# Grouped circular convolution: the first group's taps loaded ready-made, the other groups' lanes made between convolutions

**Profiler page.** How to read it: one execution, slowest core, us unless ns; L and a number is a source line. 1 busy time by engine, 2 the same in 40 slices (tenths; PEclk the granted TensorE clock), 3 DMA queues, 4 the chain that set the end, 5 groups by cost and what they waited for, 6 DMA issues and landing times.

```text
span 130.8 us, 1261 instructions; the slowest of 8 cores (127.1 to 130.8 us)
## 1 busy us (share of the span) xinstructions
PE 100.7 (77%) x284; PEld 76.2 (58%) x284; DVE 96.7 (74%) x227; ACT 70.2 (54%) x122; POOL 74.5 (57%) x142
## 2 busy tenths in 40 slices
PE   0039991699979479999999999999999999990000
PEld 0024351598866235787886888878877888870000
DVE  0005788699998767999979999989799999872000
ACT  3105934169269696693599996993980380010000
POOL 0000016569979695878976999996997760030000
PEclk9999999999995555999999999999999999999555
DMA  4999999999999999998889999999999999999731
GB/s 113 270 293 331 308 362 339 345 345 338 332 339 335 309 276 399 322 378 339 214 286 421 359 326 270 332 335 388 412 336 345 322 299 326 299 316 306 229 125 64
DMA packets 4947, 40.48 MB, mean 310 GB/s; under 512 B 716, under 2 KB 828, under 8 KB 1564
## 3 DMA queue, kind: packets, MB, share of 16 engines
q1 hardware_dynamic: 3328, 27.53, 61.4%
q10 hardware_dynamic: 1612, 12.88, 31.8%
HBM read 21.13 MB, written 19.27 MB: 309 GB/s over the span
## 4 chain that ended last, share of the span: by engine, by line
PE 63%; DMA 16%; issue 4%; POOL 3%; DVE 3%; ACT 2%; ACTq 0%; POOLq 0%
PE conv L664 53%; DMA xt<-x_wide 10%; PE conv L632 7%; DMA xn<-shifted_taps 6%; DVE st L477 2%; PE p_mean L638 1%; ACT taps L578 1%; PE p_var L647 1%; POOL xn L436 1%; DVE xt L513 1%; POOL xt L443 1%; PE p_var L646 1%; ACTq L598 0%; POOL dev L411 0%; ACT kept L587 0%
## 5 line engine op out<-in xcount | busy, mean ns | idle before, releaser
L664 PE MATMUL conv<-xn,taps 112*112 112x448 f32 (+1 forms) x216 | 86.3, 553 | 4.4 <-ACT kept L587 3.4
L664 PEld LDWEIGHTS conv<-xn,taps 112*112 112x112 f32 x216 | 64.0, 316 | 18.7 <-ACT kept L587 5.2
L477 DVE BATCH_NORM_STATS2 st<-xt 112x6 f32<-112x336 f32 x128 | 55.6, 494 | 4.6 <-DMA xt<-x_wide 3.4
L443 POOL TENSOR_TENSOR xt<-xt,kept 112x448 f32<-112x448 f32 (+1 forms) x47 | 42.9, 935 | 11.5 <-ACT kept L587 10.0
L571 ACT ACTIVATE xn<-xt,shift,rstd 112x672 f32<-112x672 f32 x43 | 39.0, 947 | 7.3 <-POOL shift L426 6.3
L513 DVE SCALAR_TENSOR_TENSOR xt<-conv,bias_and_sides,xt 112x448 f32<-112x448 f32 (+1 forms) x61 | 38.8, 659 | 2.4 <-PE conv L664 1.4
L587 ACT ACTIVATE kept<-conv,bias_and_sides 112x448 f32<-112x448 f32 (+1 forms) x47 | 24.3, 551 | 11.7 <-PE conv L664 11.1
L436 POOL TENSOR_SCALAR xn<-xt,rstd,shift 112x672 f32<-112x672 f32 x19 | 17.0, 902 | 0.5
L632 PE MATMUL conv<-xn 56*112 56x384 f32 x14 | 9.6, 861 | 8.7 <-DMA xn<-shifted_taps 8.7
L409 POOL TENSOR_TENSOR dev<-st,nmean 112x32 f32<-112x32 f32 (+1 forms) x9 | 2.2, 239 | 19.4 <-ACT nmean L557 19.4
L578 ACT ACTIVATE taps<-conv,bias_and_sides 112x384 f32<-112x384 f32 x12 | 6.1, 585 | 9.2 <-DMA bias_and_sides<-columns 7.6
(11 more groups left out here) (21 smaller groups left out, 22.8 us busy)
## 6 DMA issues: line engine op xcount, KB each, us to landing
out<-xt SPq DMA_DIRECT2D x15, 1176.0 KB, 13.3
xt<-x_rest ACTq DMA_DIRECT2D x6, 1176.0 KB, 16.7
xt<-x_wide SPq DMA_DIRECT2D x4, 1344.0 KB, 20.3
xt<-x_wide ACTq DMA_DIRECT2D x4, 1344.0 KB, 11.9
xt<-x_wide SPq DMA_DIRECT2D x4, 672.0 KB, 8.8
out<-xt SPq DMA_DIRECT2D x1, 784.0 KB, 7.4
out<-xt SPq DMA_DIRECT2D x1, 392.0 KB, 11.7
xn<-shifted_taps ACTq DMA_DIRECT2D x1, 84.0 KB
```

The lines of the kernel that those rows point to most:

```text
L443: nc.gpsimd.tensor_tensor(cell, cell, kept_of(i, c), ALU.add).then_inc(pool_added, 1)
L477: ins = nc.vector.bn_stats(st[:, j, (b - STEPS[j][1]) * STATS_PER_BATCH + s, :], cell)
L664: nc.tensor.matmul(bank(i, c), taps[:, u // PER_GROUP, :, c], xn_cell(i, c), start=True, stop=True).then_inc(conv_ready, 1)
```

**Starting point.**

| what | value |
|---|---|
| time, median of 3 (lowest to highest) | 131.65 us (130.97 to 132.04) |
| the profiled execution's own time | 132.55 us |
| its span on the slowest core, core 7 | 130.8 us |
| spans of the 8 cores | 127.1 to 130.8 us |
| busy: TensorE, VectorE, GpSimd, ScalarE | 100.7, 96.7, 74.5, 70.2 us |
| DMA | 40.48 MB, mean 310 GB/s |
| mean granted TensorE clock, core 7, and the others | 0.909, and 0.934 to 0.957 |

**Task.**

```python
B, C, H, W = (32, 384, 56, 56)
def _gn(v, G=32, eps=1e-5):
    g = v.reshape(B_, G, C_ // G, H_, W_)
    m = jnp.mean(g, axis=(2, 3, 4), keepdims=True)
    s = jnp.var(g, axis=(2, 3, 4), keepdims=True)
    return ((g - m) / jnp.sqrt(s + eps)).reshape(v.shape)
...
x_cat = jnp.concatenate([x, x[:, :, :-1, :]], axis=2)
out = jax.lax.conv_general_dilated(x_cat, weight, window_strides=(1, 1), padding='VALID',
    dimension_numbers=('NCHW', 'OIHW', 'NCHW'), feature_group_count=x.shape[1])
...
return x + (out + bias[None, :, None, None])     # x of the convolution is _gn(x)
```

**Modification.** The taps of the first group come from memory as the finished blocks (two loads of 56 x 56 x 12 values), into a tile whose other blocks are set to zero by VectorE and GpSimd. Lanes are made only for the other three groups (288 columns each instead of 384), all through one bank, at places in passes 0 to 2, and all 14 layings-out are ScalarE's. Unit 0 is loaded in six parts (four of one batch, two of two batches) instead of four of two. Only units 0 to 2 are padded from 112 to 128 partitions in memory, where it was units 0 to 4. The small table of bias and sides goes first in SyncE's queue. The tables that order the other work between convolutions are all new. `WARM` is zero, so no extra matmuls are issued.

```diff
-FIRST_PARTS = 4
-PART = UNIT // FIRST_PARTS
+FIRST_CUTS = (0, 1, 2, 3, 4, 6)
+FIRST_PARTS = len(FIRST_CUTS)
-WIDE = (0, 1, 2, 3, 4)
-SP_LOADS = 3
+WIDE = (0, 1, 2)
+SP_LOADS = 2
 ACT_CHANNELS = (
...
-STATS_FIRST = 19
+STATS_FIRST = 12
...
+LANE_AT = ((0, 0), (0, 2), (0, 4), (1, 2), (1, 6), (1, 10), (2, 9))
+LAY_AT = ((0, 0), (0, 0), (0, 1), (0, 2), (0, 6), (0, 7), (1, 1), (1, 2), (1, 3), (1, 4), (1, 5), (1, 5), (2, 9), (2, 10))
+WARM = (0, 0, 0)
...
+        made = p_mean[:, RS * BP:RS * BP + LANE * LATER * CG].rearrange("k (g r c) -> k r g c", g=LANE, r=LATER)
...
+            sp.dma_start(bias_and_sides[:], columns).then_inc(columns_loaded, 16)
             for q in range(FIRST_PARTS):
                 load_first(q)
...
+            nc.gpsimd.memset(taps[:, 0, H:P, :], 0.0).then_inc(taps_zeroed, 1)
...
+            nc.vector.memset(taps[:, 0, 0:H, :], 0.0).then_inc(taps_zeroed, 1)
...
-            act.dma_start(picks, row_picks).then_inc(picks_loaded, 16)
-            act.dma_start(shifted, shifted_taps).then_inc(shifted_loaded, 16)
-            act.dma_start(bias_and_sides[:], columns).then_inc(columns_loaded, 16)
+            act.wait_ge(taps_zeroed, 2)
+            for side in range(PAR):
+                rows = slice(side * H, (side + 1) * H)
+                act.dma_start(taps[rows, 0, rows, :], first_taps).then_inc(first_taps_loaded[side], 16)
+            act.dma_start(lane_rows, lane_parts).then_inc(lane_parts_loaded, 16)
...
-            for lane in range(DVE_LANE):
-                lay_out(lane)
             negmean(0)
-            for lane in range(DVE_LANE + 1, LANES_N):
-                lay_out(lane)
...
-            for lane in range(DVE_LANE + 1):
-                make_lane(lane)
             pe.wait_ge(consts_set, 2 * PAR)
             mean(0)
-            for lane in range(DVE_LANE + 1, LANES_N):
-                make_lane(lane)
             variance(0)
...
             for i in range(len(PASSES)):
                 for c in range(CG):
+                    for lane in range(LANES_N):
+                        if LANE_AT[lane] == (i, c):
+                            make_lane(lane)
```

More of the change, by code:

```diff
@@ L45 @@
 LANES_N = H // LANE
-DVE_LANE = 5
+LATER = GROUPS - 1
 XS = 6
@@ L82 @@
     (0, 1, 2, 3, 4, 5, 6, 7, 8, 9, 10, 11),
[L83 to L87, removed]
-    (0, 6, 7),
+    (0, 2, 6, 9, 10, 11),
+    (0, 6, 7),
+    (2, 3, 4, 5, 6, 7, 8, 11),
+    (0, 1, 2, 8),
+    (0, 1, 4, 5, 10),
+    (0, 1, 3, 7, 8, 10),
+    (0,),
     (),
-    (6,),
 )
-STATS_FIRST = 19
+STATS_FIRST = 12
 STATS_BY = (
[7 rows of a table removed]
[7 rows of a table added]
     (128, 128, 128, 128, 128, 128, 128, 128, 128, 128, 128, 128),
@@ L106 @@
 CHAIN_AT = {
[L107 to L112, removed]
@@ L113 @@
-    "invert": ((0, 9), (1, 4), (1, 11), (2, 10), (3, 10), (4, 6), (5, 11), (7, 2)),
-    "newton": ((0, 1), (0, 10), (1, 2), (2, 10), (3, 5), (4, 3), (5, 6), (6, 8)),
+    "mean": ((0, 0), (1, 1), (1, 11), (2, 3), (3, 9), (4, 6), (6, 0), (7, 3)),
+    "negmean": ((0, 0), (0, 11), (1, 6), (2, 1), (3, 10), (4, 5), (6, 0), (6, 11)),
+    "deviations": ((0, 0), (0, 8), (1, 9), (2, 2), (3, 6), (4, 2), (5, 6), (6, 9)),
+    "variance": ((0, 2), (1, 2), (2, 1), (2, 6), (3, 11), (4, 10), (6, 1), (7, 4)),
@@ L115 @@
+    "add_vars": ((0, 7), (1, 2), (2, 2), (2, 6), (3, 10), (4, 9), (5, 10), (7, 2)),
+    "root": ((0, 1), (1, 2), (2, 1), (2, 3), (4, 0), (4, 10), (6, 1), (7, 4)),
+    "invert": ((0, 8), (1, 4), (2, 3), (2, 8), (4, 2), (4, 10), (6, 1), (7, 3)),
+    "newton": ((0, 1), (1, 0), (2, 4), (2, 6), (4, 0), (4, 7), (6, 0), (7, 1)),
 }
 NORM_BY = (
[L118 to L125, removed]
+    "act pool dve pool pool act act pool".split(),
+    "act act act pool pool pool pool act".split(),
+    "act act pool pool dve pool act pool".split(),
+    "act act act pool pool act act act".split(),
+    "pool act pool dve act act act act".split(),
+    "act act act pool act act pool act".split(),
@@ L126 @@
+    "act pool pool act pool act act act".split(),
+    "dve pool act pool act dve act pool".split(),
 )
 NORM_AT = (
-    (BEFORE, BEFORE, (0, 0), BEFORE, (0, 7), (0, 4), (0, 4), (0, 1)),
[7 rows of a table removed]
+    (BEFORE, BEFORE, (0, 3), BEFORE, (0, 3), (0, 5), (0, 8), (0, 3)),
[7 rows of a table added]
 )
 ACT_LOADS = {
[L139 to L148, removed]
-}
+    (0, 0): ((2, 0),),
@@ L152, in step_of @@
+    (0, 4): ((2, 1),),
+    (0, 5): ((3, 0),),
+    (0, 11): ((3, 1),),
+    (1, 1): ((4, 0),),
+    (1, 2): ((4, 1),),
+    (1, 11): ((5, 0),),
+    (3, 2): ((5, 1),),
+    (3, 7): ((6, 0),),
+    (4, 4): ((6, 1),),
+    (4, 11): ((7, 0),),
+    (5, 1): ((7, 1),),
+}
+LANE_AT = ((0, 0), (0, 2), (0, 4), (1, 2), (1, 6), (1, 10), (2, 9))
+LAY_AT = ((0, 0), (0, 0), (0, 1), (0, 2), (0, 6), (0, 7), (1, 1), (1, 2), (1, 3), (1, 4), (1, 5), (1, 5), (2, 9), (2, 10))
+WARM = (0, 0, 0)
 def step_of(n, b):
@@ L158, in steps_due, with sides_due @@
     return [j for j, at in enumerate(CHAIN_AT[op], 1) if at == place]
+def sides_due(place):
+    return [k for k in range(PAR * LANES_N) if LAY_AT[k] == place]
 def batches_due(engine, place):
@@ L192, in normed_by, with build @@
     return max((k for k, (_, u, b) in enumerate(order, 1) if u == n and b < b1), default=0)
-def build(nc, x_wide, x_rest, shifted_taps, row_picks, columns, out):
+def build(nc, x_wide, x_rest, first_taps, lane_parts, columns, out):
     with ExitStack() as ctx:
@@ L211, in build @@
         bias_and_sides = sb("bias_and_sides", [P, C + PAR])
-        ones = sb("ones", [P, H])
+        ones = sb("ones", [P, P])
         avg = sb("avg", [P, P])
@@ L232, in build @@
         p_var = psum("p_var", [P, 512])
-        picks = xn[0:H, 1, 0:P + H]
-        shifted = xn[0:H, 1, P + H:P + H + LANE * C]
+        lane_rows = xt[0:H, XS - 1, FREE:FREE + P + H + LANE * LATER * CG]
+        picks = lane_rows[:, 0:P + H]
+        shifted = lane_rows[:, P + H:P + H + LANE * LATER * CG]
         x_loaded = [[sem(f"x_loaded{s}_{h}") for h in range(HALVES)] for s in range(XS)]
@@ L241, in build @@
         columns_loaded = sem("columns_loaded")
-        shifted_loaded = sem("shifted_loaded")
-        picks_loaded = sem("picks_loaded")
+        first_taps_loaded = [sem(f"first_taps_loaded{side}") for side in range(PAR)]
+        lane_parts_loaded = sem("lane_parts_loaded")
+        taps_zeroed = sem("taps_zeroed")
         small_consts_set = sem("small_consts_set")
@@ L247, in build @@
         act_laid = sem("act_laid")
-        dve_laid = sem("dve_laid")
         pool_link = sem("pool_link")
@@ L266, in build @@
         pool_added = sem("pool_added")
-        def made(lane):
-            return conv[lane % BANKS][:, 0:LANE * C].rearrange("k (g r c) -> k r g c", g=LANE, r=GROUPS)
+        made = p_mean[:, RS * BP:RS * BP + LANE * LATER * CG].rearrange("k (g r c) -> k r g c", g=LANE, r=LATER)
         def diagonal(lane, side):
             m = side * H + lane * LANE
-            return taps[:, :, m:m + LANE, :]
+            return taps[:, 1:, m:m + LANE, :]
         def half_of(n, h):
@@ L363, in load_first @@
             def load_first(q):
-                part = slice(q * PART, (q + 1) * PART)
+                part = slice(FIRST_CUTS[q] * ROW, (*FIRST_CUTS, BP)[q + 1] * ROW)
                 sp.dma_start(place(0, part), source(0, part)).then_inc(first_loaded[q], 16)
@@ L468, in stats_until @@
                     b, s = divmod(k, STATS_PER_BATCH) if n in BY_BATCH else (k % BP, k // BP)
-                    if n == 0 and k % (STATS // FIRST_PARTS) == 0:
-                        dve.wait_ge(first_loaded[k // (STATS // FIRST_PARTS)], 16)
+                    if n == 0 and s == 0 and b in FIRST_CUTS:
+                        dve.wait_ge(first_loaded[FIRST_CUTS.index(b)], 16)
                     elif n and k % (STATS // HALVES) == 0:
@@ L531, in _ @@
                 for side in range(PAR):
-                    nc.vector.tensor_scalar(m[:, side * H:(side + 1) * H], ones[:], side_of(side), value,
+                    nc.vector.tensor_scalar(m[:, side * H:(side + 1) * H], ones[:, 0:H], side_of(side), value,
                                             ALU.mult, ALU.mult).then_inc(consts_set, 1)
-            stats_until(STATS // 2)
-            lay_out(DVE_LANE)
-            stats_until(STATS * 3 // 4)
+            stats_until(STATS // 2 + 2)
             add_vars(0)
+            stats_until(STATS // 2 + 3)
             invert(0)
@@ L572, in normalize, with lay_out @@
                                          scale=coef(rstd, n, b), bias=coef(shift, n, b)).then_inc(act_normed, 1)
[L574 to L578, removed]
+            def lay_out(sides):
+                for k in sides:
+                    act.wait_ge(lane_made, k // PAR + 1)
+                    nc.scalar.activation(diagonal(k // PAR, k % PAR), made, ACT.Copy, scale=side_of(k % PAR)
                                          ).then_inc(act_laid, 1)
@@ L591, in load @@
             def load(n, h):
```

(63 more changed lines are left out.)

**Estimate beforehand.** TensorE, without a gap from 60 to 110 us, and DMA, working until 121 us, were taken to bound the kernel together. 131.65 - 1.3 (fewer bytes) - 1.0 (earlier TensorE end) = 129.3 us, range 126.2 to 132.2.

**Outcome.** New time over old: 1.033, so slower.

The changed kernel takes 136.36 us (135.13 to 139.65, 4 runs) against 131.84 us (130.97 to 132.86) for the kernel before in the same runs: 1.033 times as long, interval 1.022 to 1.045; in the execution of 139.65 us the cores of one die ran longer at a lower granted clock, and the ratio leaves it out. The profiled execution took 136.47 us; the spans of the cores are 128.4 to 134.7 us, against 127.1 to 130.8.

What follows compares the result with a forecast made beforehand.

Steps and rivals of the forecast that it cites:

- The start: At the start, statistics end at about 11 us instead of 15.3; first convolution at 17.5 to 19, some 7 us earlier.
- The price of the lanes: On TensorE between convolutions: seven lanes of 288 columns, about 1 us each, 7 us at worst, 4 where weight loads overlap.
- 1.3 us for 0.43 MB less at 335 GB/s: In DMA transfers: less padding saves 0.69 MB, ready-made taps and their table add about 0.26 MB; 1.3 us gained.
- 1.0 us more for a TensorE that would end 3 us earlier: At the end: TensorE ends near 115 us, mostly lengthening the queue of stores; 1 us of its 3 gained.
- strongest way to the other side: Passes 0 to 2 and loads: TensorE waits for ScalarE's layings-out, 112-row transfers run less evenly; 133.5 us, slower chance 0.12.

**Why the prediction was wrong.**

The forecast was 129.3 us, faster by 1.8 per cent; the kernel takes 136.36 us and is slower by 3.3 per cent.

**The start came as forecast.** First convolution at 17.5 to 19 us was said, 19.5 on the mean of the cores was measured, 6.1 us earlier than before. The single batches arrived a little slower than assumed: the statistics of the first four ended at 12.3 us on the slowest core, where 11 was said.

**The price of the lanes was about right, its place was not thought through.** Seven lanes at about 1 us, 4 to 7 us in all, was said; they take 6.8 us of TensorE. Pass 0 takes 12.3 us instead of 8.1, so two thirds of the lead are gone after one pass. Without lanes and layings-out pass 0 took 8.8 us and the kernel 1.013 times the kernel before (1.001 to 1.026) instead of 1.033 (1.022 to 1.045); the intervals overlap, so how much of the loss is the lanes' is uncertain.

**The step that failed: that DMA stays full and that only its bytes count.** The sum took off 1.3 us for 0.43 MB less at 335 GB/s and 1.0 us more for a TensorE that would end 3 us earlier, near 115 us, as if the engines kept their rate and each unit's data were there when TensorE came to it. The bytes did fall, by 0.41 MB, but the rate fell too, from 310 to 298 GB/s, and TensorE's last convolution ended at 125.6 us on the mean of the cores, where it was 118.9. Windows of core 0 from 20 to 40 us, first before, then changed (the last three columns are the granted TensorE clock, the DMA share and GB/s):

```profile
20.00:40.00 20.00, 15.03 (x58) 13.73 (x57) 17.97 (x50) 10.53 (x27) 14.67 (x36) 1.00 0.99 342
```

```profile
20.00:40.00 20.00, 20.00 (x64) 15.00 (x64) 15.79 (x43) 11.82 (x29) 13.03 (x31) 1.00 0.89 273
```

On the mean of the cores 10.87 MB had moved by 40 us instead of 12.25, and by 100 us the difference was 1.94 MB. Of these 1.94 MB 0.41 are bytes that the changed kernel need not move at all. The other 1.53 MB are work that it is behind, 4.6 us at 335 GB/s by estimate; the mean span grew by 3.6 us.

Three things slowed the loads between 24 and 57 us. First a gap: SyncE's loads end with unit 1, which landed at 23.7 us on core 0, and ScalarE, now busy with lanes and evictions, issues unit 2's halves at 20.0 and 25.5 us. Second the padding: unit 3's first half, read without it and with no store beside it, came at 240 GB/s on the mean of the cores, with it at 325 before. Third the stores, which the head start itself brings forward: the first moved bytes from 41.5 us on instead of 48.1, and from 42 to 48 us the stores had 184 GB/s and the loads 179 (means of the cores).

The prediction named slower transfers of 112 rows, together with lanes that make TensorE wait, as its strongest way to the other side, at 133.5 us, and gave slower by over 1 per cent 0.12. The slower transfers were there. But with the padding of units 3 and 4 put back alone the kernel took 1.031 times the kernel before (1.021 to 1.041), so by themselves they do not explain the loss.

**The main cause: the data of the last unit lands 9.0 us later, at 102.7 us instead of 93.7 on the mean of the cores, and the changed kernel waits for it.** On all eight cores of the changed kernel the chain of work that ended last runs through a load of the last unit (before, on five). Between the convolutions of pass 7 TensorE has the matmuls that average this unit's statistics, so pass 7 takes 13.8 us instead of 9.8, and the last convolution ends 6.7 us later. The span grew by 3.6 us and not by 6.7, since more stores had gone by then: 10.75 MB of them when the last load landed, where it was 8.99, and what was left to store behind the last convolution took 6.8 us instead of 9.9. Time from the last load to the end (means of the cores, us; differences are of unrounded values):

```
                                                     last load    span   difference
before                                                  93.7     128.8      35.0
before, unit 2 issued late                             101.1     136.4      35.3
changed                                                102.7     132.4      29.6
changed, units 3 and 4 padded                          103.4     133.3      29.8
changed, no lanes                                      101.9     130.8      28.8
changed, unit 2 by SyncE                               102.6     133.6      31.0
changed, last loads issued earlier                     102.7     133.3      30.6
changed, unit 2 by SyncE and the next loads earlier    110.7     140.0      29.3
changed, stores held until unit 4 is there             108.3     138.7      30.5
changed, stores held and the loads of before           101.4     133.8      32.4
changed, unit 2 by SyncE, padded, no lanes             102.9     132.2      29.3
```

In the new order it is 29 to 32 us in every run, also in the two in which the last load came 5.5 and 8.0 us later still. In the kernel before, the likeness of 35.0 and 35.3 does not say that. There unit 2 alone was issued at 26 us, the next loads behind it, so that almost nothing moved from about 22 to 28 us; the time rose to 1.069 times (1.051 to 1.086). But on seven of its eight cores the chain's last load is one of unit 4, landed at 55.9 to 61.4 us, and behind it the chain is TensorE's convolutions almost alone: the gap delayed the last load and the end alike. What that run shows is that a gap in the loads early on is not made good.

**What makes the last load late.** Landings of the half-units from unit 2 on, in the order in which they came (us, means of the cores):

```
          unit 2        units 3 and 4            unit 5        units 6 and 7
before    26.4  30.6    34.9  38.9  42.9  48.2   54.7  60.6    72.4  79.6  86.8  93.7
changed   27.3  34.6    39.7  45.8  51.7  57.4   63.8  71.9    79.8  87.1  96.9 102.7
later by   0.9   4.0     4.8   6.9   8.8   9.2    9.1  11.3     7.4   7.5  10.1   9.0
```

The whole lag is there when unit 4 has landed, at 57.4 us. Behind it the loads are one half-unit behind and stay so. ScalarE's issues of loads on core 0 from 37 us on, first before, then changed:

```profile
37.34 0.33 ACTq L596 DMA_DIRECT2D xt<-x_rest  x1
37.80 0.36 ACTq L596 DMA_DIRECT2D xt<-x_rest  x1
61.29 0.34 ACTq L596 DMA_DIRECT2D xt<-x_rest  x1
64.55 0.32 ACTq L596 DMA_DIRECT2D xt<-x_rest  x1
68.80 0.32 ACTq L596 DMA_DIRECT2D xt<-x_rest  x1
80.95 0.32 ACTq L596 DMA_DIRECT2D xt<-x_rest  x1
```

```profile
37.12 0.32 ACTq L609 DMA_DIRECT2D xt<-x_rest  x1
42.01 0.32 ACTq L609 DMA_DIRECT2D xt<-x_rest  x1
59.64 0.32 ACTq L609 DMA_DIRECT2D xt<-x_rest  x1
65.14 0.32 ACTq L609 DMA_DIRECT2D xt<-x_rest  x1
72.00 0.32 ACTq L609 DMA_DIRECT2D xt<-x_rest  x1
82.07 0.32 ACTq L609 DMA_DIRECT2D xt<-x_rest  x1
82.61 1.85 ACTq L609 DMA_DIRECT2D xt<-x_rest  x1
```

At 61 us the kernel before issues the first half of unit 6; at 60 us the changed one issues the second half of unit 5, whose slot holds the table for the lanes until pass 2 and whose place is in pass 3. From there on stores share the engines and a half-unit takes 6 to 10 us to land, so a step behind is not made up.

The runs divide the lag in part. Issuing the last loads earlier, with the stream behind already, left the last load at 102.7. Holding the stores until unit 4 had landed brought the first half of unit 5 to 59.9 us instead of 63.8. Undoing gap, padding and lanes together brought it to 61.6 and the bytes at 40 us back to 11.90 MB, but the last load stayed at 102.9, and the ratio at 1.016 (1.008 to 1.023); the stores still came early there and the second half of unit 5 was still issued at 61 us. With stores held, padding back, unit 2 by SyncE and the last loads at their former places, unit 4 was complete 3.4 us and the first half of unit 5 landed 0.8 us behind the kernel before, instead of 9.2 and 9.1: gap, slow reads and early stores together are most of the lag up to there. Then the held stores made a stall of their own, the last load landed at 101.4, and the kernel took 1.031 times as long (1.023 to 1.038). So it is shown where the lag arises and that the changed kernel's end waits for the last unit; how the 9 us divide is open, and no run brought the last load or the time back to those of the kernel before.

**What to carry to other kernels.**

Where DMA has work all the time, a head start of the compute engines need not buy anything: here it brought the stores forward too, into the time of the loads. Look in the chain of waits for the load that the end waits for, and count what the order of work still needs behind it; that the last load and the end move together is not enough, as an early gap moves both. When work is put into the engine that also issues loads, read that engine's issue times before and after, and look for a buffer that is lent to something else until late. Two queues in flight shared the rate here, so a load issued too early delayed the one that was needed first; and a DMA share of 1.0 is no rate, read GB/s beside it.

**What the runs showed of the hardware.**

Loads of 112 partitions were slower than padded ones of 128 when no store ran beside them. With the same packets of 10.75 KB, the share at 1.0 and no store in flight, unpadded units came at 253 and 254 GB/s on core 0 (233 to 234 on the mean of the cores), padded ones at 331 and 349 GB/s; on the mean of the cores the packets took 742 to 749 ns against 485 to 527. With stores beside them the unpadded loads of the changed kernel had 300 to 387 GB/s in sum from unit 5 on (means of the cores). The Trainium skill, SBUF — State Buffer, section "Door 1: The DMA port swizzle", says that DMA bandwidth depends on how many of the 16 ports to the buffer a transfer's partitions reach. By its table the partitions 0 to 111 reach all 16, as 0 to 127 do, so the count of ports would make no difference here; the measured rates differ all the same, and why they do is open. The padded units were not always fast: in the changed kernel with the padding restored unit 3's first half came at 283 GB/s, in the kernel before with unit 2 issued late units 2 and 3 at 298 to 325. That is open too.

Two queues of one core shared the engines about evenly: 134 and 132 GB/s on core 0 with both loading (124 and 135 on the mean of the cores), and half each with one loading and one storing (in the kernel with the last loads moved up the stores had 0.49 to 0.51 of the bytes while unit 6 and the first half of unit 7 were loaded, mean of the cores). The Trainium skill, DMA: Bandwidth & Descriptors, section "Queues, rings and completion order", says that each engine goes round its queue rows packet by packet; these shares agree with it.
